# One core: eight first expert tiles in place of eleven, the last batch's routing spread between them, tables in pieces

## The chip, the core and the metric

One core of a Trainium2 chip. The time of a run is the device time of the whole program in microseconds. The kernel before took 530.09 us, the median of three runs (528.62 to 531.62). One more execution was profiled: 527.18 us, of which its span takes 525.4 us.

## What is computed

Four batches (B = 4) of 512 tokens of width 256 pass through one block. First comes a modulated layer norm and causal attention with 16 heads of 16, in which every head's scores are exponentiated against their row maxima; then a second modulated layer norm and a mixture of experts. The router picks the two best of eight experts for each token by softmax probability, and each expert computes

```
h   = layernorm(x) * (1 + cb) + sb
p   = softmax(h @ gate_w);  two best experts e, weights p[e]
y   = sum over the two  p[e] * (silu(h @ w1[e]) * (h @ w3[e])) @ w2[e]     # 256 -> 512 -> 256
out = x + gb * y
```

The kernel computes the experts only for the tokens that chose them, so the rows that a matmul sees depend on the data.

## The kernel before, in words

All of it is one program for five engines, written by hand. `attention_steps` (L107) makes one list of steps; every engine's program loops over this list and does its own share of each step, so the list sets the order of work in every queue, SyncE's transfers (`SP`) and GpSimd's indirect transfers (`POOL`) too. The attention of the four batches goes by half batches (eight units, two groups of four heads in each). Steps of other work are spread between by times written out in `WHEN`.

**The last steps of a batch** ("back" steps, `back_steps`, L100) go row block by row block (128 tokens, four to a batch): z_rows turns the attention's sums and divides them, z_cols turns them back, out_rows multiplies with Wo (`wog`, scaled for the batch by GpSimd at the batch's first z_rows, L780) and adds the residual, norm2 is the second norm, h2_cols turns it, router multiplies with gate_w. TensorE fills one of two `misc` banks in turn, and ScalarE (z_cols, h2_cols, router) or VectorE (z_rows, out_rows) empties it. After the back steps come **gate** and **choose** 0 to 3 on VectorE (softmax and the two best), **rank** (TensorE counts earlier tokens of the same expert, VectorE writes positions `pos_i`), and eight **scatter** steps (L811), in which GpSimd stores the rows of a batch into `routed_dram`, a region for each expert.

**The experts** run as 39 tiles (`TILES`) of 128 rows of one expert. Which expert and which rows a tile has stands in `table`, which VectorE works out on one partition from the counts: `counts` (L1250) and `table` (L1263, `entries` L1222). The tiles stand in three parts: FIRST = 11 tiles from the tokens of the first three batches, MIDDLE = 14, and LAST = 14. The first and middle parts add their rows into `sum_dram`; the last part adds into `out` after `sum_dram` was copied there (L533, L745). `fill` (L624) stores null rows behind the end of each region, so that a tile's tail adds nothing. A tile k is three steps:

- `tile`: TensorE multiplies with w1 (16 matmuls into `mx[0]`, L976) and turns the rows of tile k+1 (L968). ScalarE takes the silu (L830). SyncE loads the rows of tile k+4 (`load_rows`, L518), GpSimd gathers gb of tile k+2 (L733).
- `tile_up`: TensorE multiplies with w3 (16 matmuls into `mx[1]`, L976). VectorE multiplies silu and up product (`gated`, L1290), then copies the turned rows of tile k+1 out of PSUM into the one buffer `xg_cols` (`rows_out`, L1284). ScalarE copies the w1 and w3 of tile k+2 to `up_w` (L916).
- `tile_down`: TensorE multiplies tile k-1 with w2 (8 matmuls, L986). VectorE scales the result (`y_out`, L1306), and GpSimd adds the rows in memory by an indirect transfer (L747).

At tile 0 SyncE waits for table 0, for the scatters of three batches and for z_rows of the third batch, then loads tiles 0 to 3. VectorE waits for the weights, table 0 and the last value sums, copies the weights of tiles 0 and 1 (`first_weights`, L1293), then the rows of tile 0. Loads of tile 11 and later wait for all scatters, the second table and the fill (L519). The last batch's back steps begin ahead of tile 0 with three, and the rest stand in pairs between the parts of tiles 0 to 3; its routing follows, one step in each gap:

```python
    route = [[("gate", b)], [("choose", b, 0)], [("choose", b, 1)], [("choose", b, 2)], [("choose", b, 3)],
             [("counts", 1), ("rank", b)], scatters(b)[:TT], [("table", 1)], scatters(b)[TT:], [("fill",)], [("table", 2)]]
    beside = [back[n:n + 2] for n in range(3, len(back), 2)] + route
    tiles = back[:3]
```

`own` on VectorE gives an instruction a semaphore and waits for it before the next one. The program is one `nc.Block()` (L491), at whose end every engine drains and meets the others.

## Time and profile before

| | us |
|---|---|
| median of 3 runs (lowest, highest) | 530.09 (528.62, 531.62) |
| profiled execution | 527.18 |
| its span | 525.4 |
| TensorE matmuls busy | 475.8 (91%) |
| VectorE busy | 281.1 (54%) |
| ScalarE busy | 255.4 (49%) |
| GpSimd busy | 219.2 (42%) |

The profile is of one execution. Times in its views are us from the start of the span. PE is TensorE's matmuls, DVE VectorE, ACT ScalarE, POOL GpSimd, SP SyncE; an engine's name with q is its queue (sequencer). In a timeline each line has the start, the time taken, engine, line of the kernel, operation, out<-in, shape and count, and in brackets how long the engine stood idle before it and what released it. The chain of waits is the chain of work that ended last, each piece followed back to what released it. PEclk is the granted clock of TensorE as a share of 2.4 GHz: 1.00 is 2.4 GHz, 0.50 is 1.2 GHz.

### The profile page before, as it was taken

The numbers are of one execution on the slowest core, as the hardware profiler recorded it, in microseconds if no ns is written. First come the engines' busy times: TensorE is split into PE (matmuls) and PEld (weight loads), VectorE is DVE, ScalarE is ACT, GpSimd is POOL, SyncE is SP. The second block draws the span as 40 slices with busy tenths as digits, with TensorE's granted clock in tenths as the row PEclk, the third lists the DMA queues.
The fourth block names the chain that finished last, engine by engine and source line by source line (L and its number), as shares of the span: only waits on it lengthen the run. The fifth ranks groups of instructions, "written<-read, shape, count | busy, mean of one in ns | idle before, by whom it ended". The sixth has DMA issues, their size and how long they took to land.

```text
span 525.4 us, 9987 instructions
## 1 busy us (share of the span) xinstructions
PE 475.8 (91%) x3410; PEld 349.4 (67%) x3410; DVE 281.1 (54%) x823; ACT 255.4 (49%) x417; POOL 219.2 (42%) x240
## 2 busy tenths in 40 slices
PE   7977899999989989899868998699999999999991
PEld 5343443465545645355438897699999999999980
DVE  3688688668897678685634538723223232232220
ACT  3333567555666466647652473145444444454410
POOL 7161221114421672445155744754543543355521
PEclk9999999999999999899897999799999999999996
DMA  8690619450520727187953244654344346454321
GB/s 285 193 240 7 182 47 265 140 167 16 166 64 1 231 66 190 42 276 252 317 183 85 52 83 100 135 95 76 73 72 73 69 76 141 126 88 86 62 30 20
DMA packets 40548, 63.98 MB, mean 122 GB/s; under 512 B 4647, under 2 KB 31471, under 8 KB 38931
## 3 DMA queue, kind: packets, MB, share of 16 engines
q1 hardware_dynamic: 31475, 48.87, 30.8%
q0 software_dynamic: 9024, 14.47, 16.1%
q8 instruction: 28, 0.46, 0.4%
q14 instruction: 21, 0.17, 0.1%
HBM read 44.05 MB, written 21.38 MB: 125 GB/s over the span
## 4 chain that ended last, share of the span: by engine, by line
PE 68%; DVE 15%; DMA 5%; issue 4%; POOL 3%; ACT 3%; SPq 1%; POOLq 0%; DVEq 0%; ACTq 0%
PE mx L976 27%; PE st L986 12%; PE pv L1098 5%; PE misc L1028 5%; PE mx L1049 4%; PE st L1081 3%; DVE mx L1381 3%; DMA arena<-split_dram 2%; DVE row_max L1385 2%; PE misc L1020 2%; PE misc L1120 2%; DMA split_dram<-arena 2%; PE st L968 2%; PE misc L1132 1%; PE st L1085 1%
## 5 line engine op out<-in xcount | busy, mean ns | idle before, releaser
L976 PE MATMUL mx<-arena 128*128 128x128 f32 x1248 | 155.6, 279 | 7.1 <-DVE arena L1284 7.1
L976 PEld LDWEIGHTS mx<-arena 128*128 128x128 f32 x1248 | 151.3, 195 | 9.7 <-DVE arena L1284 7.9
L883 ACT ACTIVATE arena<-st 128x512 f32<-128x512 f32 (+1 forms) x176 | 92.5, 555 | 53.7 <-PE st L1085 52.4
L916 ACT ACTIVATE arena<-arena 128x2048 f32 x37 | 70.7, 1912 | 52.6 <-PE mx L976 52.6
L1290 DVE TENSOR_TENSOR arena<-arena,mx 128x512 f32<-128x512 f32 x39 | 26.8, 688 | 113.1 <-PE mx L976 113.1
L1381 DVE CUSTOM_DVE_ANT_0 mx<-mx,max_mask 128x384 f32<-128x384 f32 (+1 forms) x128 | 78.3, 637 | 11.4 <-PE mx L1049 11.0
L1049 PE MATMUL mx<-arena 96*128 96x128 bf16 (+3 forms) x256 | 63.8, 303 | 13.4 <-DVE row_max L1381 5.8
L986 PE MATMUL st<-arena 128*128 x312 | 74.1, 380 | 1.5 <-DVE arena L1306 0.9
L747 POOL DMA_INDIRECT sum_dram<-arena x25 | 39.7, 1589 | 62.3 <-DVE arena L1306 58.5
L1081 PE MATMUL st<-arena 99*128 99x512 bf16 (+3 forms) x256 | 62.9, 305 | 0.5 <-ACT arena L883 0.3
L986 PEld LDWEIGHTS st<-arena 128*128 128x128 f32 x312 | 56.3, 190 | 8.0 <-issue 2.0
L830 ACT ACTIVATE arena<-mx 128x512 f32<-128x512 f32 x39 | 23.3, 597 | 76.2 <-PE mx L976 76.2
L1049 PEld LDWEIGHTS mx<-arena 96*128 96x128 bf16 x256 | 21.7, 99 | 50.6 <-DVE row_max L1381 21.2
L1098 PE MATMUL pv<-arena 128*32 128x128 f32 (+3 forms) x512 | 47.9, 455 | 0.1
L733 POOL DMA_INDIRECT arena<-gb_dram,arena x39 | 39.6, 1014 | 16.0 <-issue 11.4
L1085 PE MATMUL st<-identb,causal 128*128 128x128 bf16 (+2 forms) x176 | 43.6, 247 | 0.0
L763 POOL TENSOR_TENSOR arena<-arena 128x512 bf16<-128x512 f32 x15 | 17.3, 1157 | 62.0 <-ACT arena L859 62.0
L811 POOL DMA_INDIRECT routed_dram<-h2x,pos_i x32 | 31.8, 994 | 22.0 <-DVE pos_i L1469 13.5
L1081 PEld LDWEIGHTS st<-arena 99*128 99x128 bf16 x256 | 23.7, 101 | 22.6 <-ACT arena L883 9.4
L747 POOL DMA_INDIRECT out<-arena x14 | 22.0, 1574 | 39.6 <-DVE arena L1306 16.4
L1385 DVE TENSOR_REDUCE row_max<-mx 128x2 f32<-128x512 f32 (+1 forms) x48 | 32.1, 687 | 11.5 <-PE mx L1054 11.1
L1306 DVE SCALAR_TENSOR_TENSOR arena<-st,arena 128x256 f32<-128x256 f32 x39 | 18.9, 484 | 28.8 <-PE st L986 27.3
(194 smaller groups left out, 575.5 us busy)
## 6 DMA issues: line engine op xcount, KB each, us to landing
arena<-w SPq DMA_DIRECT2D x24, 512.0 KB, 8.2
arena<-split_dram SPq DMA_DIRECT2D x16, 384.0 KB, 5.0
split_dram<-arena SPq DMA_DIRECT2D x14, 384.0 KB, 2.5
arena<-routed_dram SPq DMA_DIRECT2D x39, 129.5 KB, 2.1
arena<-split_dram SPq DMA_DIRECT2D x16, 256.0 KB, 5.1
arena<-split_dram SPq DMA_DIRECT2D x16, 128.0 KB, 5.7
arena<-x SPq DMA_DIRECT2D x3, 512.0 KB, 8.3
arena<-wmod SPq DMA_DIRECT2D x3, 512.0 KB, 6.5
```

The lines of the kernel that those rows point to most:

```text
L733: pool.indirect_dma_start(out=gb_rows[k % GB_RING], out_offset=None, in_=gb_dram[:, :], in_offset=bass.IndirectOffsetOnAxis(ap=xg[k % XG_R ...
L747: pool.indirect_dma_start(out=sum_dram[:, :] if k < DIRECT else out.rearrange("b t d -> (b t) d"), out_offset=bass.IndirectOffsetOnAxis(ap ...
L883: act.activation(probs[k][:, h0:h0 + nh, :], src, ACT.Exp).then_inc(exp_done, 1)
L916: act.activation(up_w[k % 2].rearrange("p c j f -> p (c j f)"), arena[:, bass.ds(e * WCOLS, W2)], ACT.Copy).then_inc(up_w_ready, 1)
L976: ins = pe.matmul(bank[:, i * P:(i + 1) * P], up_w[k % 2][:, which, j, i * P:(i + 1) * P], xg_cols[:, j, :], start=(i == 0 and j == 0), st ...
L986: ins = pe.matmul(st[0][:, 0:D], hidden[k % 2][:, j, :], w, start=(j == 0), stop=(j == FK - 1))
L1049: ins = pe.matmul(bank[:, a * w:(a + 1) * w], qs[0:KS, h0 + a, i * P:(i + 1) * P], ks[0:KS, h0 + a, 0:w], start=(a == 0), stop=(nh == 1), ...
L1081: pe.matmul(st[s % ST][:, a * w:(a + 1) * w], ks[0:KB, h, k * P:(k + 1) * P], qs[0:KB, h, k * P:T], start=(a == 0), stop=False, skip_group ...
L1085: pe.matmul(diag, causal[:, :], identb[:, :].unsqueeze(1).to_broadcast([P, nh, P]), start=False, stop=True, skip_group_check=True).then_in ...
L1098: ins = pe.matmul(pv[32 * a:32 * a + 32, k * P:T], v_rows[b % 2][:, k, h, :], probs[k][:, a, :], start=(k == 0), stop=(k == TT - 1), skip_ ...
L1381: dve.tensor_tensor_reduce(mx[f % 2][:, 0:w], mx[f % 2][:, 0:w], max_mask[:, T - w:T], op0=ALU.add, op1=ALU.max, scale=1.0, scalar=NEG, ac ...
L1385: dve.tensor_reduce(row_max[:, u % 2, i, h0:h0 + nh], mx[f % 2][:, 0:nh * w].rearrange("p (h s) -> p h s", h=nh), AX_X, ALU.max).then_inc( ...
```

## The change

FIRST goes from 11 to 8 and LAST from 14 to 17, MIDDLE stays 14. The eight first tiles need only batches 0 and 1: their counts are taken behind batch 1, and the row loads of tile 0 wait for the scatters of two batches. No back step stands ahead of tile 0 any more; they go in triples between the parts of the tiles. In the routing, rank stands beside choose 3 and counts between the two halves of the scatters, and the tables are cut into five pieces with a gap for each (two for table 0). Loads of tile 8 and later are issued from tile 6 on. The running sum over the experts is one product with a triangle and one reduce in place of seven operations, and some operations are fused. The turned rows have two buffers; VectorE copies them in `tile`, ahead of the gated product, and TensorE waits by itself for silu and gated product of the tile before. `up_w` takes the place of the last stack of the scores, so VectorE's first weight copy waits for the last score instead of the last value sum, and rows 0 are copied between the two weight copies. GpSimd's drain at the end of the block is switched off.

```diff
-FIRST, LAST = 11, 14
+FIRST, LAST = 8, 17
+LATE = 2
+TAB = max(MIDDLE, LAST)
-                    spread(s, WHEN["first_tiles"], [("counts", 0), ("table", 0)])
+                    spread(s, WHEN["first_tiles"], [("counts", 0), ("table", 0, 0), ("table", 0, 1)])
-    route = [[("gate", b)], [("choose", b, 0)], [("choose", b, 1)], [("choose", b, 2)], [("choose", b, 3)],
-             [("counts", 1), ("rank", b)], scatters(b)[:TT], [("table", 1)], scatters(b)[TT:], [("fill",)], [("table", 2)]]
-    beside = [back[n:n + 2] for n in range(3, len(back), 2)] + route
-    tiles = back[:3]
+    route = [[("gate", b)], [("choose", b, 0)], [("choose", b, 1)], [("choose", b, 2)], [("choose", b, 3), ("rank", b)],
+             scatters(b)[:TT], [("counts", 1)], scatters(b)[TT:] + [("fill",)]]
+    route += [[("table", stage, part)] for stage in (1, 2) for part in range(5 - 2 * stage + stage // 2)]
+    beside = [back[n:n + 3] for n in range(0, len(back), 3)] + route
+    tiles = []
...
+def loads_at(tile):
+
+    def at(k):
+        return max(0, k - AHEAD if k < FIRST else max(k - AHEAD, FIRST - LATE))
+
+    return [k for k in range(TILES) if at(k) == tile]
...
-        xg_cols = scratch(D).rearrange("p (j t) -> p j t", j=DK)
+        up_w = [scratch(W2).rearrange("p (c j f) -> p c j f", c=2, j=DK) for _ in range(2)]
+        xg_cols = [scratch(D).rearrange("p (j t) -> p j t", j=DK) for _ in range(2)]
...
-        block = ctx.enter_context(nc.Block())
+        block = ctx.enter_context(nc.Block(no_gpsimd_drain=True))
...
-                            sp.wait_ge(scattered[i], 16 * 2 * (B - 1))
+                            sp.wait_ge(scattered[i], 16 * 2 * 2)
                         wait_filled(sp, ("z_rows", (B - 1) * TT - 1))
-                        for k in range(AHEAD):
-                            load_rows(k)
-                    if key[1] + AHEAD < TILES:
-                        load_rows(key[1] + AHEAD)
+                    for k in loads_at(key[1]):
+                        load_rows(k)
...
                 elif kind == "tile_up" and key[1] + 2 < TILES:
                     k = key[1] + 2
+                    if k == FIRST:
+                        act.wait_ge(table_ready, 2)
+                    if k == DIRECT:
+                        act.wait_ge(table_ready, 3)
...
                 pe.wait_ge(cols_copied, k + 1)
                 pe.wait_ge(up_w_ready, k + 1)
+                if k >= 1:
+                    pe.wait_ge(silu_done, k)
                 up(k, 0, gate_mm)
...
                 elif kind == "tile_up":
+                    if key[1] >= 1:
+                        pe.wait_ge(hidden_ready, key[1])
                     up(key[1], 1, up_mm)
...
-                    b = (B - 2, B - 1)[key[1]]
+                    b = (1, B - 1)[key[1]]
...
             def prefix(number):
 
-                own(dve.tensor_copy(ends[:, 0, :], number))
-                for n, d in enumerate((1, 2, 4)):
-                    own(dve.tensor_copy(ends[:, n + 1, 0:d], ends[:, n, 0:d]))
-                    own(dve.tensor_tensor(ends[:, n + 1, d:E], ends[:, n, d:E], ends[:, n, 0:E - d], ALU.add))
+                own(dve.tensor_tensor(summed[:, :, :], upto[:, :, :], number.unsqueeze(1).to_broadcast([1, E, E]), ALU.mult))
+                own(dve.tensor_reduce(ends[:, :], summed[:, :, :], AX_X, ALU.add))
...
+            def fill_table(stage, part):
+
+                if (stage, part) == (0, 0):
+                    passed(FIRST, ntile[:, :])
                     share(took[:, :], ntile[:, :], FIRST)
+                elif (stage, part) == (0, 1):
+                    entries(0, FIRST)
+                elif (stage, part) == (1, 0):
+                    prefix(ntile[:, :])
                     share(took_last[:, :], ntile[:, :], LAST)
                     own(dve.tensor_tensor(skipped[:, :], took[:, :], took_last[:, :], ALU.add))
                     own(dve.tensor_scalar(count_f[:, :], count_f[:, :], float(P - 1), None, ALU.add))
+                elif (stage, part) == (1, 1):
+
                     whole_tiles(nmiddle[:, :])
                     own(dve.tensor_tensor(nmiddle[:, :], nmiddle[:, :], skipped[:, :], ALU.subtract))
+                    passed(MIDDLE, nmiddle[:, :], skipped[:, :])
+                elif (stage, part) == (1, 2):
+                    entries(FIRST, MIDDLE, skipped[:, :])
+                elif (stage, part) == (2, 0):
+                    passed(LAST, took_last[:, :], took[:, :])
                 else:
+                    entries(DIRECT, LAST, took[:, :])
...
                 dve.wait_ge(xg_turned, k + 1)
-                dve.tensor_copy(xg_cols.rearrange("p j t -> p (j t)"), st[1][:, 0:D]).then_inc(cols_copied, 1)
+                if k >= 2:
+                    dve.wait_ge(up_mm, k - 1)
+                dve.tensor_copy(xg_cols[k % 2].rearrange("p j t -> p (j t)"), st[1][:, 0:D]).then_inc(cols_copied, 1)
...
                 if kind == "tile_up":
-                    tile(key[1])
+                    gated(key[1])
...
                         dve.wait_ge(table_ready, 1)
+                        dve.wait_ge(st_filled, SLOTS * GROUPS)
+                        first_weights(0)
                         dve.wait_ge(pv_done, 4 * GROUPS)
-                        for n in range(2):
-                            first_weights(n)
                         rows_out(0)
+                        first_weights(1)
+                    if key[1] + 1 < TILES:
+
+                        rows_out(key[1] + 1)
```

In the new file `passed` takes the two comparisons and `entries` the reduces and casts of the former `entries`.

## Rows read from the trace of the kernel before

**Rows 1.** The page: the span, and the row loads of the tiles (us to landing).
```profile
span 525.4 us, 9987 instructions
...
arena<-routed_dram SPq DMA_DIRECT2D x39, 129.5 KB, 2.1
```

**Rows 2.** The chain of waits in tile 8: start us, us, what.
```profile
340.00 1.78 PE mx L976 x16
341.79 0.22 PE st L968 x2
...
343.79 1.73 PE st L986 x8
```

**Rows 3.** TensorE's timeline where it stood, from 257 us to tile 7.
```profile
257.38 0.17 PE L1153 MATMUL misc<-chosen,earlier 128*128 128x8 bf16 x1 [0.89 <-DVE before L1453]
...
268.27 1.50 PE L1098 MATMUL pv<-arena 128*32 128x384 f32 x24
...
272.18 0.41 PE L1112 MATMUL misc<-ident,zn 128*128 128x128 f32 x2 [0.97 <-DVE zn L1399]
...
277.28 3.78 PE L976 MATMUL mx<-arena 128*128 128x128 f32 x16 [1.35 <-DVE arena L1284]
...
301.59 0.58 PE L1132 MATMUL misc<-gate_sb,h_cols 128*128 128x8 f32 x4 [0.51 <-ACT h_cols L898]
...
332.45 3.78 PE L976 MATMUL mx<-arena 128*128 128x128 f32 x16 [5.76 <-DVE arena L1284]
```

**Rows 4.** VectorE's timeline: first weight copies, positions, the middle table's first and last operations.
```profile
274.53 2.36 DVE L1296 COPY arena<-arena 128x2048 f32 x2 [0.76 <-issue]
...
323.77 0.17 DVE L1469 CAST pos_i<-pos_f 128x8 int32<-128x8 f32 x1
...
324.25 0.14 DVE L1217 TENSOR_TENSOR took_last<-ends,ntile 1x8 f32<-1x8 f32 x1
...
330.84 0.42 DVE L1247 CAST table<-tab_v 1x14 int32<-1x14 f32 x1
331.30 0.16 DVE L1248 CAST table<-tab_v 1x14 int32<-1x14 f32 x1
```

**Rows 5.** Closing records of two queues: duration ns min/median/max, first and last start.
```profile
L242 POOLq DRAIN  x1: 9231/9231/9231, 516.0 to 516.0; - x1
...
L242 SPq DRAIN  x1: 7/7/7, 520.1 to 520.1; - x1
```

**Rows 6.** The chain of waits: the register load, back steps, and tile 4's start.
```profile
273.43 0.05 DVEq L1326
...
288.78 0.44 PE misc L1106 x4
...
291.00 0.86 PE misc L1120 x4
291.86 0.22 PE misc L1112 x2
...
304.45 0.35 PE misc L1132 x4
...
309.03 1.78 PE mx L976 x16
```

**Rows 7.** GpSimd's timeline: the third batch's last scatter, one of the last batch.
```profile
269.15 0.96 POOL L811 DMA_INDIRECT routed_dram<-h2x,pos_i  x1 [0.30 <-issue]
...
330.33 0.96 POOL L811 DMA_INDIRECT routed_dram<-h2x,pos_i  x1 [0.30 <-issue]
```

**Rows 8.** Windows of 1 us: us, busy by engine (x), PEclk, DMA share, GB/s.
```profile
259.00:260.00 1.00, 1.00 (x8) 0.00 (x0) 0.83 (x7) 0.49 (x1) 0.00 (x0) 0.50 1.02 387
...
273.00:274.00 1.00, 0.02 (x1) 0.00 (x0) 0.68 (x2) 0.98 (x2) 0.00 (x0) 1.00 0.00 0
```

**Rows 9.** ScalarE's timeline: a weight copy in tile 2.
```profile
299.26 1.91 ACT L916 ACTIVATE arena<-arena 128x2048 f32 x1 [1.80 <-PE mx L976]
```

**Rows 10.** SyncE's queue: the loads of tiles 11 to 13, the first after the last scatters.
```profile
340.40 7.03 SPq L536 DMA_DIRECT2D arena<-routed_dram  x3
```

More of the change, by code:

```diff
@@ L304, in build @@
         gb_rows = [scratch(D) for _ in range(GB_RING)]
-        up_w = [scratch(W2).rearrange("p (c j f) -> p c j f", c=2, j=DK) for _ in range(2)]
         xs_late = sb("xs_late", [P, TT, D])
@@ L360, in build @@
         ntile = sb("ntile", [1, E])
-        ends = sb("ends", [1, 4, E])
+        ends = sb("ends", [1, E])
+        upto = sb("upto", [1, E, E])
+        summed = sb("summed", [1, E, E])
         took = sb("took", [1, E])
@@ L365, in build @@
         skipped = sb("skipped", [1, E])
[L366 to L369 removed]
+        tile_no = sb("tile_no", [1, TAB])
+        tab_a = sb("tab_a", [1, TAB, E])
+        tab_b = sb("tab_b", [1, TAB, E])
+        tab_v = sb("tab_v", [1, 3, TAB])
         table = sb("table", [1, 2, TILES], I32)
@@ L975, in up @@
                     for j in range(DK):
-                        ins = pe.matmul(bank[:, i * P:(i + 1) * P], up_w[k % 2][:, which, j, i * P:(i + 1) * P], xg_cols[:, j, :],
+                        ins = pe.matmul(bank[:, i * P:(i + 1) * P], up_w[k % 2][:, which, j, i * P:(i + 1) * P], xg_cols[k % 2][:, j, :],
                                         start=(i == 0 and j == 0), stop=(i == FK - 1 and j == DK - 1), skip_group_check=True)
@@ L1236, in entries @@
-                own(dve.tensor_reduce(tab_v[:, 1, 0:n], b, AX_X, ALU.add))
+                own(dve.tensor_tensor(tab_a[:, 0:n, :], tile_no[:, 0:n].unsqueeze(2).to_broadcast(wide),
+                                      ends[:, :].unsqueeze(1).to_broadcast(wide), ALU.is_ge))
+                own(dve.tensor_tensor(tab_b[:, 0:n, :], tab_a[:, 0:n, :], number.unsqueeze(1).to_broadcast(wide), ALU.mult))
+            def entries(to, n, start=None):
+                own(dve.tensor_reduce(tab_v[:, 0, 0:n], tab_a[:, 0:n, :], AX_X, ALU.add))
+                own(dve.tensor_reduce(tab_v[:, 1, 0:n], tab_b[:, 0:n, :], AX_X, ALU.add))
@@ L1241, in entries @@
-                own(dve.scalar_tensor_tensor(out=tab_v[:, 3, 0:n], in0=tab_v[:, 0, 0:n], scalar=float(REGION),
-                                             in1=tab_v[:, 2, 0:n], op0=ALU.mult, op1=ALU.add))
-                if start is not None:
-                    own(dve.tensor_scalar(tab_v[:, 3, 0:n], tab_v[:, 3, 0:n], float(NULL_ROW), None, ALU.min))
-                    own(dve.tensor_scalar(tab_v[:, 0, 0:n], tab_v[:, 0, 0:n], float(E - 1), None, ALU.min))
-                own(dve.tensor_copy(table[:, 0, to:to + n], tab_v[:, 0, 0:n]))
@@ L1307, in y_out @@
                                          in1=gb_rows[k % GB_RING], op0=ALU.mult, op1=ALU.mult).then_inc(y_copied, 1)
-            def tile(k):
-                gated(k)
-                if k + 1 < TILES:
-                    rows_out(k + 1)
             for key in STEPS:
```

45 lines of the change are left out of this document (16 added, 29 removed).

## The prediction

> **What bounds the kernel now.** I read the page first, then the chain of waits, then each engine's timeline around the places where the chain leaves TensorE, and the last records of the queues. The profiled execution took 527.18 us, its span is 525.4 us [rows 1], so 1.8 us lie around the span. From tile 8 on (340.0 us) the chain is TensorE alone: 1.78 + 0.22 + 1.79 + 1.73 = 5.52 us a tile [rows 2], 31 tiles long. Nothing of the change takes a matmul out of a tile, so that stretch only moves. Three places are left.
>
> **The start of the tiles.** The last value sum ends about 269.8; tile 0's first product starts at 277.28, at half speed: 3.78 us for 16 matmuls that take 1.78 later [rows 2, 3]. In between stand three steps of the last batch, the row loads, which wait for the third batch's scatters, and VectorE's two weight copies (2.36 us [rows 4]).
>
> **The table.** At tile 7 TensorE stands still for 5.76 us before the product at 332.45 and runs that one at 3.78 us [rows 3]. VectorE worked on the middle table in one piece from 324.25 to 331.46, ahead of tile 6's gated product and tile 7's rows [rows 4]. Before the change rows k+1 follow gated(k) on VectorE, and only one down product (1.73 us) covers both, so any long piece shows.
>
> **The end.** SyncE is through with its wait for the last store at 520.1; GpSimd's closing drain begins at 516.0 and takes 9.23 us, to 525.2 [rows 5].
>
> **The drain away.** What ends the span is then SyncE at 520.1 plus the barrier's 0.2: 525.4 - 520.3 = **5.1 us** less. Bounds: 0, if the launch itself waits as long for GpSimd's queues in the 1.8 us around the span; 5.1, since the last store must still land. I take 5.1, because the landing is seen by SyncE and the record lasts 5 us beyond it.
>
> **The start.** Row loads now need only batches 0 and 1, scattered long before, and table 0, written about 264; they land by 267. VectorE needs the last score (done where the last value sums begin, 268.3 [rows 3]), then the register load, 1.1 us (273.43 to 274.53 now [rows 4, 6]), then one copy of 1.2 us: 269.5 to 270.7; then rows 0 (0.4 us). That would start tile 0 at 271.05. But the eighth scatter is on GpSimd from 269.15 to 270.1 [rows 7], and a cast of 14 numbers on VectorE took 0.42 us, until the scatter at 330.33 ended, where its neighbour took 0.16 [rows 4, 7]. So I let the copy wait until 270.1: tile 0 at **271.7**, 5.6 us earlier. The sum without this hold is 0.65 us less. The Trainium skill, page "SBUF — State Buffer", section "SBUF: two separate sides", says that whichever of a two-port VectorE operation and a GpSimd operation starts first keeps the shared pair for its whole length; the 0.42 us above agree. By that rule the second weight copy would also hold tile 0's gathers, for up to 1.2 us, which eats the spare microsecond of wog below and leaves the sum as it is. I expect TensorE's clock to stay up over the 1.5 us without work before tile 0: at 273 it was still full, behind gaps of 0.8 and 0.97 us [rows 3, 8].
>
> **The last batch's steps** are not removed. The three that stood ahead go behind tile 0's product, and triples instead of pairs stand between the parts. TensorE's own work from tile 0 to tile 4: tile 0 without a down product 3.8, three tiles of 5.52, and four rows of 0.44 + 0.22 + 0.87 + 0.22 + 0.35 = 2.10 us (z_rows, z_cols, out_rows, h2_cols, which are two transposes like z_cols, router), 8.4 together [rows 2, 6]: 28.8 us. Gaps, going through the new order engine by engine: z_cols 12 right behind z_rows 12 waits for VectorE, 0.9 (0.97 now [rows 3]); z_rows 14 for its bank, 0.4; out_rows 13 for a copy that stands behind ScalarE's weight copy of 1.91 us [rows 9], 0.4; small ones 0.5; router 15, the last, whose columns stand behind such a copy, 1.9. Together 4.1, so tile 4 starts at 271.7 + 32.9 = **304.6**; now it is 309.03 [rows 6]. GpSimd's three gathers come before the fourth batch's wog product (some 6 us from 270.4, an estimate); out_rows 12 needs it at 277.5, so it is hidden by about a microsecond.
>
> **Rank moves next to choose.** At tile 4 TensorE has turned rows 5 and must wait in its queue for choose 3, which on VectorE stands behind rows 5: 0.4 + 1.0 + latency = 1.55 us of standing, then 0.25 of tiny matmuls. pos_i is ready 6.1 us after tile 4's start. Tile 5 starts 7.4 us after tile 4, at 312.0; tile 7 at 323.1.
>
> **Tables in pieces.** 35 serial operations in 7.2 us become pieces of 7 to 10 (0.19 us each, 0.29 the wide ones): at most 2.1 us. With two row buffers VectorE has 3.5 us from turned rows to their use, and 3.7 from up product to down product. All five pieces fit, so this stop and its slow product go: 5.76 + 2.0 us. The cover is the free VectorE of a tile (1.5 of 5.52 us used); without the second buffer each piece would show with all but 0.7 us.
>
> **What is late next: the rows of tile 8.** They need all scatters of the last batch. Now, from pos_i to the first load behind the scatters it is 323.94 to 340.40 = 16.5 us [rows 4, 10], with one store and one gather among eight scatters of 1.27 us; the new order puts the same ten on GpSimd, so again 16.5. Then 2.1 us of landing [rows 1]: the rows are there at 304.6 + 6.1 + 16.5 + 2.1 = 329.3. The fill's eight transfers and the middle table are earlier. Now those rows are for tile 11 and wanted at 354; in the new kernel TensorE wants them after tile 7's first product, at 323.1 + 1.8 = 324.9. It stands **4.4 us**, and the clock goes with it, 1.5 of the 2.0 us seen above. Tile 8 starts at 329.3 + 0.2 + 1.8 + 1.7 + 1.5 = **334.5** against 340.0: 5.5 us gained. Behind it all is as before: the store of the sums is again six tiles behind the first direct one, and three tiles more or less in either region cost TensorE the same.
>
> **Sum:** 5.5 + 5.1 = 10.6 us; 527.18 becomes 516.6. The profiled execution is 2.9 below the median of the runs, 530.09; that gives 519.5.
>
> **Rivals.**
> A (my forecast, 0.48): **519.5**.
> B, no stand for tile 8 (0.19): scatters and fill are through by 324.9. For it: its gathers and stores may be taken later than I think. Against: 16.5 us once measured. It gives back 4.4 + 1.5: **513.6**.
> C, the clock (0.17): short stands, 1.5 us before tile 0, 1.55 at rank, the gaps of the triples, bring it down. For it: after 0.89 us at 257.38, in loosely filled work, it was 0.50 at 259 [rows 3, 8]. Against: it stayed full over the gaps ahead of 273. Two falls of 2 us: **523.5**. The Trainium skill, page "TensorE: Matmul & The Clock Gate", section "A second HAM failure mode: psum-queue depth-cycling", tells of a kernel whose clock swings from short idle times between groups of matmuls; here only the loosely filled stretch shows it.
> D, the drain is not what ends the execution (0.09): the change does not do what it says, and the time goes outside the span: **524.6**.
> E, slower (0.07 for reaching no gain): the last batch's twelve copies on ScalarE (z_cols, h2_cols, router) each stand behind a weight copy of 1.91 us [rows 9], and TensorE, with triples in its queue and no spare step to do, shows each. That is 22.9 us in place of the 2.3 counted, 20.6 more: **540**. It cancels the gain from seven copies in full and is slower by 0.5% from nine. For it: two such waits in my sum, and one shows now, 0.51 us at 301.59 [rows 3]. Against: the four rows run interleaved, and most copies find ScalarE free.
>
> **Numbers.** A measurement of this kernel can tell about 0.5% (2.65 us) from no change. Faster by more: A, B, C, D and none of E, less 0.03 for C and D together: 0.90. Within: 0.06. Slower: 0.04. The range goes from just below B to a little beyond D: 513.0 to 525.5; that leaves out E, C and D together, and anything below B.
>
> **What would show it.** Right: a last record of GpSimd's queue without 9 us; tile 0 near 271.7; no VectorE piece over 2.1 us and none named as releaser of a product; TensorE waiting for a row load once, at tile 8, about 4 us. Wrong: tile 8 starts more than 3 us from 334.5 after 271.7, tile 4 later than 308 (gaps or clock), or the time around the span grown by 5.

## The result and the profile after

| | before | after |
|---|---|---|
| median of 20 runs each (lowest, highest), us | 529.6 (525.57, 531.62) | 525.69 (519.34, 531.46) |
| ratio, 95% interval | | 0.990 (0.9869 to 0.993) |
| profiled execution, us | 527.18 | 528.28 |
| its span, us | 525.4 | 526.5 |
| TensorE busy, us | 475.8 | 480.3 |

By the ratio the change makes the kernel faster by 1.0%, some 5 us, where 2.0% (10.6 us) was forecast. The ratio leaves out the slow runs, six of the 20 of after that lie more than 1.5% above its fastest and none of before; by all 20 runs of each the medians differ by 3.9 us, 0.7%. The median of after, 525.69 us, lies just above the forecast's range (513.0 to 525.5), and 0.990 of before's median, 524.3 us, just inside it. The profiled execution of after is one of its longer ones, longer even than that of before, so the two spans say nothing of the gain. What can be compared is the stages inside them. The attention of all four batches is the same code in all kernels here; it ends with the last value sums. The span falls into three parts at that end and at the start of tile 8:

| us | last value sums end | from there to tile 0 | to tile 4 | to tile 8 | tile 8 to the span's end | span |
|---|---|---|---|---|---|---|
| before | 269.8 | 7.5 | 39.1 | 70.1 | 185.6 | 525.4 |
| after | 273.0 | 3.3 | 42.0 | 72.7 | 180.7 | 526.5 |
| forecast | 269.8 | 1.9 | 34.8 | 64.7 | 180.3 | 514.8 |

(Each start is that of the tile's first product in TensorE's timeline, minus the end of the product `pv` with 24 matmuls. The forecast's are 271.7, 304.6 and 334.5 minus 269.8; its span is 525.4 - 10.6, and its last part 514.8 - 334.5.) The last part came as forecast, 4.8 us shorter. The middle, where 5.4 us were to be gained, is 2.6 us longer in this execution. The first part says nothing of the change: it was between 267.8 and 274.3 us in the fourteen profiles of this study, with stretches of half clock at other places in each.

The page of after, with the line on the clock, and what bounds it:

```profile
span 526.5 us, 9998 instructions
...
PE 480.3 (91%) x3410; PEld 352.3 (67%) x3410; DVE 280.8 (53%) x795; ACT 255.1 (48%) x417; POOL 219.0 (42%) x240
...
PEclk8887999999999989899996999999999999999999
```

TensorE's timeline of after, where it stood, to be read against [rows 3]:

```profile
271.55 1.50 PE L1115 MATMUL pv<-arena 128*32 128x384 f32 x24
274.93 0.41 PE L983 MATMUL st<-ident,arena 128*128 128x128 f32 x2 [1.87 <-DMA arena<-routed_dram]
276.36 3.78 PE L991 MATMUL mx<-arena 128*128 128x128 f32 x16 [1.03 <-DVE arena L1310]
...
282.32 0.66 PE L1129 MATMUL misc<-ident,zn 128*128 128x128 f32 x2 [0.90 <-DVE zn L1423]
...
283.63 2.94 PE L991 MATMUL mx<-arena 128*128 128x128 f32 x16
...
288.98 1.10 PE L1137 MATMUL misc<-wog,zn_cols 128*128 128x256 f32 x4 [0.38 <-ACT zn_cols L905]
...
306.79 0.58 PE L1149 MATMUL misc<-gate_sb,h_cols 128*128 128x8 f32 x4 [1.91 <-ACT h_cols L909]
...
318.79 0.17 PE L1172 MATMUL misc<-chosen,earlier 128*128 128x8 bf16 x1 [1.55 <-DVE before L1477]
...
340.43 0.69 PE L983 MATMUL st<-ident,arena 128*128 128x128 f32 x2 [4.75 <-DMA arena<-routed_dram]
340.91 3.30 PE L991 MATMUL mx<-arena 128*128 128x128 f32 x16
```

The 5.76 us before tile 7's product are gone. In their place stand the waits that the forecast named: 0.9 at z_cols, 1.91 at the last router, 1.55 at rank, 4.75 for the rows of tile 8. And there is something that the forecast did not have: the first two products of the tiles take 3.78 and 2.94 us where 1.95 is usual. The windows (the granted clock is the column after the five engines) tell that this is the clock:

```profile
272.00:290.00 18.00, 13.52 (x85) 11.62 (x78) 7.75 (x15) 5.56 (x8) 8.16 (x9) 0.72 0.43 107
290.00:310.00 20.00, 17.33 (x130) 16.00 (x128) 7.56 (x20) 10.00 (x19) 11.62 (x17) 1.00 0.23 54
```

The kernel before lost it at tile 0 as well, 3.78 us at 277.28 [rows 3]; the forecast had counted on its staying up in the new order.

The chain of waits between 261 and 277 shows why tile 0 comes at 3.3 and not at 1.9:

```profile
261.58 11.86 DMA arena<-w
273.44 0.04 DVEq L1346
...
276.36 3.78 PE mx L991 x16
```

The last weights land at 273.44, 0.4 us behind the last value sums, and VectorE begins with the register load ahead of its first copy only then. The last transfer of them takes 11.86 us from issue to landing, with the DMA engines full (their share was 1.03 from 262 to 272). The row loads ahead of tile 0 were late too: issued at 269.63, landed at 274.9, 5.3 us where [rows 1] has 2.1. They did not set the start in this execution: the chain goes through the weights, and VectorE copied the turned rows at 275.91, when its weight copy was done.

### The profile page after: what moved, and what is told of

Read it like the earlier page. It is cut to its first block, busy times and chain, and to the rows that moved or that the text cites. A ratio compares the mean times of both kernels' runs of the same rounds, so it can differ in the third digit from the quotient of the medians.

```text
span 526.5 us, 9998 instructions
## 1 busy us (share of the span) xinstructions
PE 480.3 (91%) x3410; PEld 352.3 (67%) x3410; DVE 280.8 (53%) x795; ACT 255.1 (48%) x417; POOL 219.0 (42%) x240
## 4 chain that ended last, share of the span: by engine, by line
PE 67%; DVE 12%; DMA 9%; issue 4%; ACT 3%; SPq 3%; POOL 1%; DVEq 0%; ACTq 0%; POOLq 0%
PE mx L991 26%; PE st L1001 12%; PE misc L1045 5%; PE mx L1066 5%; PE pv L1115 4%; DVE mx L1405 3%; PE st L1098 3%; DMA arena<-w 2%; DMA arena<-split_dram 2%; PE misc L1137 2%; PE misc L1037 2%; PE st L983 2%; DMA split_dram<-arena 2%; DVE row_max L1409 2%; DMA arena<-wk 1%
## 5 line engine op out<-in xcount | busy, mean ns | idle before, releaser
L1066 PE MATMUL mx<-arena 96*128 96x128 bf16 (+3 forms) x256 | 66.0, 314 | 12.1 <-DVE row_max L1405 5.4
L1098 PE MATMUL st<-arena 99*128 99x512 bf16 (+3 forms) x256 | 62.8, 305 | 0.5 <-ACT arena L894 0.3
L758 POOL DMA_INDIRECT sum_dram<-arena x22 | 35.0, 1589 | 52.2 <-DVE arena L1332 47.9
L841 ACT ACTIVATE arena<-mx 128x512 f32<-128x512 f32 x39 | 23.3, 597 | 64.6 <-PE mx L991 64.6
L758 POOL DMA_INDIRECT out<-arena x17 | 26.8, 1575 | 47.7 <-DVE arena L1332 24.5
L744 POOL DMA_INDIRECT arena<-gb_dram,arena x39 | 39.5, 1012 | 15.8 <-issue 11.7
L1310 DVE COPY arena<-st 128x256 f32<-128x256 f32 x39 | 16.5, 424 | 53.2 <-PE st L983 53.2
```

The costliest lines, as they stand in the source:

```text
L744: pool.indirect_dma_start(out=gb_rows[k % GB_RING], out_offset=None, in_=gb_dram[:, :], in_offset=bass.IndirectOffsetOnAxis(ap=xg[k % XG_R ...
L758: pool.indirect_dma_start(out=sum_dram[:, :] if k < DIRECT else out.rearrange("b t d -> (b t) d"), out_offset=bass.IndirectOffsetOnAxis(ap ...
L1066: ins = pe.matmul(bank[:, a * w:(a + 1) * w], qs[0:KS, h0 + a, i * P:(i + 1) * P], ks[0:KS, h0 + a, 0:w], start=(a == 0), stop=(nh == 1), ...
L1098: pe.matmul(st[s % ST][:, a * w:(a + 1) * w], ks[0:KB, h, k * P:(k + 1) * P], qs[0:KB, h, k * P:T], start=(a == 0), stop=False, skip_group ...
```

## The experiments

Every ratio is against the kernel before, timed on the same chip beside it. The diffs are against the changed kernel, except the first. The offsets in the text (tile 8 at 68.6) are us from the end of the last value sums, as in the table.

### The drain alone, and the order alone

First the kernel before with the new end:

```diff
-        block = ctx.enter_context(nc.Block())
+        block = ctx.enter_context(nc.Block(no_gpsimd_drain=True))
```

> The kernel before with GpSimd's closing drain off and nothing else. Theory (the drain ends the span): 5.1 us less, 524.5 us beside 529.6, and the last record of the span within 0.5 us of SyncE's last landing; the time around the span stays 1.8 us. Rival (the launch waits for GpSimd's queues anyway): the span loses 5 us and the time does not move, so that the time around the span grows to 7 us.

Measured: 522.39 us against 530.94, 0.9858 (0.9819 to 0.9896). Closing records of the queues (ns, and start):

```profile
L242 SPq DRAIN  x1: 7/7/7, 519.3 to 519.3; - x1
...
L242 POOLq EVENT_SEMAPHORE  x2: 17/17/17, 519.4 to 519.4; - x2
```

GpSimd's record of 9.23 us [rows 5] is gone, all queues close at 519.4, and the span ends at 519.5. Around the span lie 1.8 us as before (521.26 - 519.5), so nothing was moved outside it: the rival that the drain does not end the execution is false. Tile 8 to the end takes 180.85 us in place of 185.56, 4.7 less. The interval by the times, 5.5 to 9.6 us, lies a little above that. The lowest of the six times is 4.9 us under the lowest of before (521.08, 526.02) and the highest 5.4 under the highest (526.39, 531.80), so a part of the interval may be how the six fell within that spread; these runs don't settle it.

Then the changed kernel with the old end, all else of the change kept:

```diff
-        block = ctx.enter_context(nc.Block(no_gpsimd_drain=True))
+        block = ctx.enter_context(nc.Block())
```

> The changed kernel with the drain on again. Theory: 4.5 to 5.1 us more than the changed kernel's 525.7, so 530.5, no faster than the kernel before: the drain then is the whole measured gain. Rival (the order of the tiles brings 5 us too, and the chip-wide half-speed stretches hide it): 4.5 us or less above 525.7, and 2 to 3 us below the kernel before.

Measured: 530.62 against 530.94, 1.0027 (0.9995 to 1.0059). **The whole reordering gains nothing in the time**: its share lies between 0.05% faster and 0.6% slower. What the change gains is the drain. (That stretches at half clock are chip-wide, as the rival has it, no run of one core shows.) Tile 8 to the end takes 185.9. This profile has full clock at tile 0, where that of after had not:

```profile
271.44 2.05 PE L991 MATMUL mx<-arena 128*128 128x128 f32 x16 [1.52 <-DVE arena L1310]
...
297.91 0.60 PE L1149 MATMUL misc<-gate_sb,h_cols 128*128 128x8 f32 x4 [1.90 <-ACT h_cols L909]
298.82 3.42 PE L1001 MATMUL st<-arena 128*128 x8 [0.31 <-issue]
...
332.95 0.69 PE L983 MATMUL st<-ident,arena 128*128 128x128 f32 x2 [4.75 <-DMA arena<-routed_dram]
333.44 3.12 PE L991 MATMUL mx<-arena 128*128 128x128 f32 x16
```

Tile 0 starts at 1.95 where 1.9 was forecast, with its product at full clock. Tile 4 comes at 38.1 (34.8), tile 8 at 68.6 (64.7). It is not wholly undisturbed: the down product behind the last router ran at 3.42 us in place of 1.99. So even this execution gains only 1.5 us at tile 8, and the profiled one of after loses 2.6.

### The wait for the rows of tile 8

Three ways to shorten it. First, the eight scatters of the last batch together, with counts and fill behind them, in place of two halves with a gap's work between:

```diff
-             scatters(b)[:TT], [("counts", 1)], scatters(b)[TT:] + [("fill",)]]
+             scatters(b), [("counts", 1)], [("fill",)]]
```

> The changed kernel with all eight scatters of the last batch in one gap and counts behind them, so that no store and no gather of the tiles (1.9 + 1.3 us) stands between them on GpSimd. Theory (tile 8's rows are late because GpSimd's queue is): the rows come 3.2 us earlier, TensorE's stand ahead of turned rows 8 falls from 4.75 to about 1.5 us and its clock stays up, 3 to 5 us less in all. Rival (the fill's eight transfers or the table end that wait): counts and fill come no earlier, so the stand stays above 4 us and the time is the same.

Measured: 519.05 against 530.94, 0.9801 (0.9766 to 0.9836), where the change itself has 0.990 (0.9869 to 0.993). Tile 8 at 65.3.

```profile
297.37 3.67 PE L1001 MATMUL st<-arena 128*128 x8 [0.35 <-issue]
...
330.18 0.44 PE L983 MATMUL st<-ident,arena 128*128 128x128 f32 x2 [3.16 <-DMA arena<-routed_dram]
```

The stand is 3.16 us instead of 4.75, and the product behind it ran at full clock (1.95), where after has 3.30: 1.6 and 1.35 us. SyncE's waits say what is next:

```profile
SPq L536 <- DMA routed_dram<-h2x,pos_i: 1.8, 1, 1.8
SPq L537 <- DMA routed_dram<-null_rows: 0.8, 1, 0.8
```

The scatters came 2.5 us earlier for SyncE (1.8 us of waiting in place of 4.3), but now the null rows of the fill, issued a gap later, end last. So the fill was moved into the gap of the scatters:

```diff
-             scatters(b)[:TT], [("counts", 1)], scatters(b)[TT:] + [("fill",)]]
+             scatters(b) + [("counts", 1), ("fill",)]]
```

> As the run with the scatters together, and counts and fill in the same gap, 1.8 us ahead of where they were. Theory (there the stand of 3.16 us ahead of turned rows 8 ended with the fill's null rows, 1.6 us behind the scatters): the stand falls to 1.5 to 1.7 us, ended by the scatters, and tile 8 starts 63.5 us behind the last value sums in place of 65.3 where the start is undisturbed. Rival (the scatters alone set it): the stand stays at 3 us.

Measured: 523.25 against 530.63, 0.9854 (0.981 to 0.9897).

```profile
340.38 0.69 PE L983 MATMUL st<-ident,arena 128*128 128x128 f32 x2 [2.56 <-DMA arena<-routed_dram]
```

The stand went to 2.56 us, not further: SyncE still waits 2.3 us for scatters and 0.3 for null rows. The time is not better than with the fill a gap later. The profiled execution had the clock low at tile 0, as that of after, and tile 8 came at 72.5. This kernel has its scatters together too, and its interval overlaps both that of the run before it and that of the change. So neither whether the earlier fill helps nor how much the scatters together bring by themselves (1.0% by one run, 0.5% by the other) is settled.

The third way turns the matter round: what does the earlier limit of eight tiles bring at all? With eleven first tiles, as before, and everything else of the change:

```diff
-FIRST, LAST = 8, 17
+FIRST, LAST = 11, 14
...
-                            sp.wait_ge(scattered[i], 16 * 2 * 2)
+                            sp.wait_ge(scattered[i], 16 * 2 * 3)
...
-                    b = (1, B - 1)[key[1]]
+                    b = (B - 2, B - 1)[key[1]]
```

> The changed kernel with eleven first tiles from three batches and fourteen last ones again; order, pieces, buffers and drain stay as changed. Theory (two batches buy an early tile 0 and sell it again at tile 8): tile 0 starts about 6.5 us behind the last value sums in place of 1.9 to 3.3, its product at half speed, but no stand ahead of turned rows 8; tile 8 starts 68 to 70 us behind the last value sums, as with eight (68.6), and the time is within 1.5 us of the changed kernel's 525.7. Rival (the early start counts): 4 to 5 us slower than the changed kernel. Other rival (the stand counts): 4 us faster.

Measured: 523.33 against 530.32, 0.9884 (0.9835 to 0.9933), the same as with eight.

```profile
279.29 0.66 PE L983 MATMUL st<-ident,arena 128*128 128x128 f32 x2 [6.92 <-DMA arena<-routed_dram]
```

```profile
273.32 2.55 DMA routed_dram<-h2x,pos_i
...
277.03 2.13 DMA arena<-routed_dram
```

The stand moved: 6.92 us ahead of tile 0, none at tile 8, which came at 69.0. The chain there (second block) is eight scatters of GpSimd, one each 1.26 us, until the last lands at 275.87, then the row load of 2.13. Eleven tiles wait at the front for the third batch's scatters, eight wait at the back for the fourth batch's. Both times it is GpSimd's queue that is behind the wait, and moving the wait from one place to the other does not pay.

### The second buffer and the table's pieces

`rows_out` after the gated product again, the pieces and both buffers kept. In this order the second buffer has nothing to do: the gated product of tile k waits for the last product that reads the rows of tile k, and only then are the rows of tile k+1 copied. So it stands for the kernel without the second buffer.

```diff
                 if kind == "tile_up":
                     gated(key[1])
+                    if key[1] + 1 < TILES:
+                        rows_out(key[1] + 1)
...
                         first_weights(1)
-                    if key[1] + 1 < TILES:
-
-                        rows_out(key[1] + 1)
```

> The changed kernel with the turned rows copied behind the gated product again (the two buffers and all pieces stay). Theory of the prediction (without the new order each piece of the table shows with all but 0.7 us): five new stands of TensorE of 0.6 to 1.4 us at tiles 5 and 6, partly paid by a shorter stand at tile 8. Rival (the pieces alone do it, since each has a gap to itself, and VectorE has 3.8 us from a tile's start to its gated product): no new stand, the 1.55 us ahead of the last rank shrinks since choose 3 no longer stands behind rows 5, and the time is the same or up to 1.5 us less.

Measured: 526.85 against 530.32, 0.9888 (0.9848 to 0.9928): no difference from the change. One new stand is in the trace, and it is short:

```profile
333.77 2.05 PE L991 MATMUL mx<-arena 128*128 128x128 f32 x16 [0.64 <-DVE arena L1310]
```

The rank stand is 1.31 in place of 1.55 and that of tile 8 3.97 in place of 4.75, so what is lost here was in part taken off there. The prediction's claim that without the second buffer each piece shows with all but 0.7 us is wrong: of the pieces, which take 1.4 to 2.4 us, one shows, with 0.64 us.

Then the other way round, the order kept and each table in one gap:

```diff
-    route += [[("table", stage, part)] for stage in (1, 2) for part in range(5 - 2 * stage + stage // 2)]
+    route += [[("table", stage, part) for part in range(5 - 2 * stage + stage // 2)] for stage in (1, 2)]
```

> The changed kernel with the middle table's three pieces in one gap and the last table's two in the next; both buffers and the new order stay. Theory (the rows of tile 8 are the limit, so the pieces buy nothing that arrives): new stands of 2 to 3 us at tiles 6 and 7, the stand ahead of turned rows 8 shorter by as much, tile 8 and the time where they were, within 1 us. Rival (the pieces are what removed the old stop of 5.76 us): tile 8 later by 2 to 3 us, and the time with it.

Measured: 523.87 against 530.32, 0.9882 (0.9836 to 0.9928): again the same as the change.

```profile
333.99 1.99 PE L1001 MATMUL st<-arena 128*128 x8 [1.32 <-DVE arena L1332]
...
337.29 2.05 PE L991 MATMUL mx<-arena 128*128 128x128 f32 x16 [1.32 <-DVE arena L1310]
...
340.71 0.44 PE L983 MATMUL st<-ident,arena 128*128 128x128 f32 x2 [1.37 <-DMA arena<-routed_dram]
```

The table shows with two stands of 1.32 us, but TensorE would have stood for the rows of tile 8 anyway: that stand is 1.37 in place of 4.75. The three sum to 4.0 us. The rows landed 25.1 us behind tile 4's start, as in after (25.4). Cutting the table buys nothing while those rows are the limit, and this is where the 5.76 us of before went: into a wait that stood behind it.

### The start, and the clock

VectorE's first copies wait for the last landed weights. Here they wait for those of experts 1, 2, 3 and 5 alone (besides the one that was loaded early), and ScalarE's first copy waits for the rest. It leans on the tiles' experts: tiles 0 and 1 must be of the ones waited for.

```diff
-                    load_weights(e, last_w_loaded)
+                    load_weights(e, last_w_loaded if e in (1, 2, 3, 5) else rest_w_loaded)
...
-                        dve.wait_ge(last_w_loaded, 16 * 3 * (E - EARLY))
+                        dve.wait_ge(last_w_loaded, 16 * 3 * 4)
...
+                    if k == 2:
+                        act.wait_ge(rest_w_loaded, 16 * 3 * 3)
                     act.wait_ge(up_mm, k - 1)
```

> The changed kernel with VectorE's first two weight copies waiting for the weights of experts 0, 1, 2, 3 and 5 only, and ScalarE's first copy for the rest (it leans on tiles 0 and 1 being of those experts, as they are with these inputs). Theory (where tile 0 starts late, the last weights have not landed): tile 0 starts 1.3 to 1.9 us behind the last value sums in every execution, the clock stays up there, and the slow runs of the changed kernel go: median 2 to 3 us less, 523. Rival (the row loads are as late as the weights, since they share the DMA engines): TensorE's wait moves to turned rows 0 and the time stays.

Measured: 524.19 against 530.32, 0.9893 (0.9858 to 0.9929). Tile 0 starts at 2.1 with its product at full clock (2.05 us), and tile 8 at 69.1, but the time is that of the change. In the chain a row load of 4.41 us has taken the weights' place:

```profile
267.80 4.41 DMA arena<-routed_dram
```

It is the same DMA engines, one transfer later. This split moves the limit of the start and does not remove it.

Matmuls of no use were put into the stands, to hold the clock up: 8 and 4 of them around the turning of rows 0, 6 ahead of rank, 16 ahead of the rows of tile 8.

```diff
                     b = key[1]
+                    if b == B - 1:
+                        keep_busy(6)
                     pe.wait_ge(chosen_ready, b + 1)
...
+                    keep_busy(8)
                     turn_rows(0)
+                    keep_busy(4)
...
+                if k + 1 == FIRST:
+                    keep_busy(BUSY)
                 if k + 1 < TILES:
                     turn_rows(k + 1)
```

> The changed kernel with matmuls of no use (512 columns into a PSUM bank that the tiles don't use) where TensorE stands: 8 and 4 around turned rows 0, 6 ahead of the last rank, 16 ahead of turned rows 8. Theory (the clock is what the start lost: 3.78 and 2.94 us for products of 1.79): the granted clock stays at 1.00 from 270 us to tile 9, tile 0's first product takes 1.8 us, the second too, the one behind rows 8 as well: 3 to 5 us less. Rival (the stands end by the same other engines, and only they count): the products are faster and what follows waits as long, under 1 us less.

Measured: 522.26 against 530.94, 0.984 (0.9808 to 0.9871). From 262 to 340 us the granted clock is 1.00 throughout:

```profile
262.00:340.00 78.00, 69.30 (x536) 54.90 (x535) 41.40 (x158) 36.18 (x56) 43.94 (x47) 1.00 0.50 133
```

and tile 8 is at 68.6 in an execution whose weights were late (tile 0 at 3.7), where after had 72.7 from tile 0 at 3.3. By the times it is 0.6% below the change, with intervals that just touch.

Next the largest gap by itself. The last router's columns stand behind a weight copy of ScalarE (1.91 us); here, on top of the scatters of the run before, it gets a gap of its own:

```diff
-    beside = [back[n:n + 3] for n in range(0, len(back), 3)] + route
+    beside = [back[n:n + 3] for n in range(0, len(back) - 3, 3)] + [back[-3:-1], back[-1:]] + route
```

> As the run before this one, with the last router in a gap of its own, behind tile 1's down product in place of ahead of it; the routing starts one gap later. Theory: TensorE's stand of 1.90 us ahead of that router goes, with the clock's fall behind it, and tile 4 starts 2 to 4 us earlier (34 to 36 us behind the last value sums); half of it is given back at tile 8, since the gap more puts choose and the scatters 1.8 us later against the tiles: 1 to 2 us less in all. Rival (the last batch's chain to the rows of tile 8 is what counts, and it does not get shorter): the stand ahead of rows 8 grows by what the start gained, and the time stays.

Measured: 527.65 against 530.63, 0.996 (0.9923 to 0.9998). It is slower by 1% than the kernel with the early fill, which it was built on and timed beside (0.9854).

```profile
315.16 0.17 PE L1172 MATMUL misc<-chosen,earlier 128*128 128x8 bf16 x1 [1.86 <-DVE before L1477]
...
316.15 3.50 PE L1001 MATMUL st<-arena 128*128 x8 [0.65 <-issue]
...
337.36 0.69 PE L983 MATMUL st<-ident,arena 128*128 128x128 f32 x2 [4.77 <-DMA arena<-routed_dram]
```

The router's stand is gone, and tile 4 starts at 36.9, earlier than in any other kernel here. But routing is a gap later, the rank stand became 1.86 us and its clock fell behind it (3.50), and the rows of tile 8 are late by 4.77 again, with the clock down after them. Tile 8 is at 71.5.

### The parts that paid, together

Scatters, counts and fill in one gap, and matmuls of no use at four stands: as above at rows 0, 7 ahead of the last router, 6 ahead of rank, 6 ahead of the rows of tile 8.

> The same with the first weight copies waiting for all experts again. Theory: tile 0 between 1.5 and 3.7 us behind the last value sums, as the last weights land, and 1 us more than the run before this one in the median, 516 to 518. Rival (weights and row loads are late together): no difference.

Measured: 515.79 us (515.33 to 517.73, 6 runs) against 530.63, 0.9731 (0.9692 to 0.9769). It has the lowest median of the study. The same kernel without the matmuls of no use is the one with the early fill, timed beside it: 0.9854 (0.981 to 0.9897). So they bring 1.2% there.

```profile
271.14 2.05 PE L992 MATMUL mx<-arena 128*128 128x128 f32 x16 [0.25 <-DVE arena L1319]
...
297.60 0.58 PE L1156 MATMUL misc<-gate_sb,h_cols 128*128 128x8 f32 x4 [0.39 <-ACT h_cols L910]
...
309.48 0.18 PE L1181 MATMUL misc<-chosen,earlier 128*128 128x8 bf16 x1 [0.17 <-DVE before L1486]
...
328.60 0.44 PE L984 MATMUL st<-ident,arena 128*128 128x128 f32 x2 [0.92 <-DMA arena<-routed_dram]
```

Tile 8 starts at 64.6. The brackets are short because the matmuls of no use fill them. What they take does not come back as time, since TensorE would have waited; what is saved is the clock, which is 1.00 from 262 to 340. The chain into tile 0 still begins with the weights:

```profile
256.33 11.94 DMA arena<-w
```

The same with the weights split as above:

> Fill and scatters early, matmuls of no use where TensorE stands (8 and 4 around rows 0, 7 ahead of the last router, 6 ahead of rank, 6 ahead of rows 8), and the first weight copies waiting for five experts only. Theory: no half-speed stretch from the last value sums to the end, tile 0 at 1.5 to 2 us, tile 4 at 37.5, tile 8 at 62 to 63 us behind the last value sums; the median at 515 to 517, below all others. Rival (tile 8 hangs on rows alone): tile 8 at 65 us and 519, like the scatters together.

Measured: 517.85 against 530.63, 0.9752 (0.9701 to 0.9803). Tile 8 at 64.2 is not told from 64.6, and nor are the times. The split is not worth its condition on the experts.

## Why the prediction's direction was right and its size was not

The direction came from the drain alone. The prediction had two parts, 5.1 us from the drain and 5.5 us from the order; the first came and the second did not, so the direction would have missed without the drain. One of the prediction's own signs of being wrong came too: from tile 0 to tile 8 it took 66.7 us with the drain kept and 69.4 after, against 62.8 forecast, more than 3 us off.

**The drain (5.1 us): right.** In the two pairs that differ by nothing else the last part is 4.7 us (before) and 5.2 us (changed kernel) shorter without it. In all kernels without it that part takes 180.6 to 181.4 us, against 185.6 and 185.9 in the two that have it. Nothing came back around the span.

**The start (tile 0 at +1.9, 5.6 us earlier): one term too many and one missing.** Tile 0 came at 1.95 with the drain kept, at 3.3 after, and at 1.3 with the scatters together. The last is the forecast's sum without the hold by GpSimd (271.05 - 269.8 = 1.25), and no such hold shows there. VectorE's line is first, GpSimd's behind it:

```profile
268.35 1.23 DVE L1322 COPY arena<-arena 128x2048 f32 x1 [5.72 <-issue]
```

```profile
268.03 1.67 POOL L822 DMA_INDIRECT routed_dram<-h2x,pos_i  x1 [0.30 <-issue]
```

The copy began inside the scatter's record and took its usual 1.23 us; it was the scatter that took 1.67 us in place of 0.96. In after the copy that began at 274.53, inside a scatter's record from 274.00 to 274.96, took 1.45 us, 0.22 more. So the term of 0.65 us was 0 and 0.22. That the drain-kept profile came out at 1.95 all the same is luck: the term that was missing stood in its place, the landing of the last weights.

```profile
257.06 11.68 DMA arena<-w
```

They landed at 268.74 there, 0.7 us ahead of the last value sums' end, and at 273.44 after, 0.4 behind it; the register load and the copy follow at once, 1.1 us later as counted. Before, VectorE came to its register load only at 273.43 [rows 6], with three steps ahead of it. The new order wants the weights from the last score on, 268.3 in before, some 5 us earlier and right where they land: the last of them was issued at 257.33 in before, and landings there took up to 11.7 us, which makes some 269.0 (an estimate). The row loads were forecast to land by 267, 2.8 us ahead of the last value sums' end; in after they were issued 3.4 us ahead of it and landed 1.9 behind it, after 5.3 us.

The other direction of the port, the gathers held by the copies, shows with the drain kept:

```profile
271.31 1.22 DVE L1322 COPY arena<-arena 128x2048 f32 x1
```

```profile
270.42 2.22 POOL L744 DMA_INDIRECT arena<-gb_dram,arena  x1 [0.57 <-issue]
...
272.95 0.96 POOL L744 DMA_INDIRECT arena<-gb_dram,arena  x1 [0.30 <-issue]
```

The gather of tile 0 came while VectorE copied weights, from 269.83 to 271.06 and again from 271.31 to 272.53, and took 2.22 us, to 272.64, where the next took 0.96: 1.26 us of delay, where the prediction had up to 1.2. The rule that the prediction cited for it, from the Trainium skill's page "SBUF — State Buffer", section "SBUF: two separate sides", lets whichever of the two operations starts first keep the shared pair of ports for its whole length. The trace agrees that one waits for the other. Which one waits does not follow from the starts of the records: both GpSimd's gather at 270.42 and its scatter at 268.03 began ahead of a copy that took its usual 1.22 or 1.23 us, and it was they that were drawn out.

**From tile 0 to tile 4 (32.9 us): the step that failed.** With the drain kept it took 36.2 us (38.1 - 1.95), after 38.7. Three things are in it.
- The gaps were listed well, one by one: 0.9, 0.38, 0.30, 1.91 against 0.9, 0.4, small ones, 1.9. But a stand costs more than its bracket. The matmuls on either side no longer overlap with a neighbour: the four transposes of z_rows take 0.66 in the timeline and not 0.44, the four matmuls with `wog` 1.10 and not 0.87. That is 0.2 us at each of eight stands, the one ahead of tile 0's product among them, some 1.7 us. (It is what remains of the 36.2 us beside the 28.8 of work, 4.2 of gaps and 1.4 of clock, not measured by itself.)
- The clock. With the drain kept, the product behind the last router's stand took 3.42 us in place of 1.99, 1.4 more. With scatters together it took 3.67. In after it stayed up there and was down at the start instead: from tile 0's first product to tile 1's it took 13.8 us (276.36 to 290.14), with the drain kept 9.8 (271.44 to 281.26), so 4.0 more. This is rival C, given a chance of 0.17 as a thing apart; the clock fell in one place or another, in some at both, in every profile of the new order without matmuls of no use, and belonged in the sum. The Trainium skill, page "TensorE: Matmul & The Clock Gate", section "A second HAM failure mode: psum-queue depth-cycling", tells of a clock that swings with short idle times between groups of matmuls. These rows agree, and the two kernels with matmuls of no use whose clock is given above, with no fall left between 262 and 340 us, bear it out.
- The rest, 0.1 to 0.2 us, is in small stands.

So the term that failed is the one for the gaps, 4.1 us: it counted the bare stands (4.2 measured) and put at nothing what they cost beside, 1.7 us of tails and 1.4 to 4.0 us of clock.

**Rank and tiles 4 to 8 (29.9 us): right.** The rank stand is 1.55 as forecast; from tile 4 to tile 8 it took 30.5 and 30.7. The rows of tile 8 stood for 4.75 (4.4) and the product behind took 3.12 and 3.30 (1.5 forecast more than 1.8). From the end of `pos_i` to the first load it is 17.1 us, 16.5 forecast. So rival B, no stand there, is false.

**The tables (no piece shows): right, but the reason was not, and it gained nothing.** The pieces take 1.4 to 2.4 us (at most 2.1 forecast), and none is named as a releaser. The cover was put down to the second buffer; with the old order, in which that buffer is idle, one piece shows, with 0.64 us. And the table in one piece costs no time, as the stand for the rows of tile 8 takes its place.

**Rival E** (ScalarE's copies behind weight copies, each shown) is false: TensorE waited for long for one of the twelve (1.91 us), and for two others 0.38 and 0.24.

**The sum.** Forecast at tile 8: 64.7. Measured with the drain kept 68.6: 1.7 of stands' tails, 1.4 of clock at the router, 0.6 of tiles 4 to 8, 0.2 of small stands and start. In after, 72.7, it is 1.4 of a start behind the weights, 1.7 of tails, 4.0 of clock, 0.8 of tiles 4 to 8 and 0.1. Before had 70.1, so the order gains 1.5 or loses 2.6 by the execution, and the times say zero (1.0027, 0.9995 to 1.0059). The gain that the forecast took from the order was there where it was taken, at tile 0 (4.2 to 5.6 us earlier) and at the table; it was given back within 70 us, to a wait behind GpSimd's scatters, to the stands of the triples and to the clock.

What stays open: why the drain alone measures 0.9858 when its stage explains 0.991; how much of the gain of the last kernels is the scatters; and why one execution loses the clock at tile 0, another at the router and a third at both. The profiles show the level after each stand, not what decides between them.

## What to carry to other kernels

When a wait goes, find the next one behind the same queue before counting the gain: here a stop of 5.76 us became one of 4.75, behind GpSimd's scatters, and neither eight tiles in place of eleven nor the table's pieces paid in front of it (0.9884 and 0.9882 without them, 0.990 with). Whether they pay with the scatters together no run tells. Count a new short stand of TensorE with its tail and with a fall of the clock, and where a stand can't be removed try a few matmuls of no use in it: they took one kernel here from 0.985 to 0.973. And time a change of many parts with its plainest part alone: one argument at the end of the block was the whole measured gain of this one.

## What the runs showed of the hardware

- GpSimd's drain at the end of a block has a record of 9.23 us [rows 5] and lengthens the span by 4.7 us in one pair of kernels and 5.2 in the other.
- The same stand of TensorE is followed by the full clock in one execution and by half of it in another. Behind 1.9 us at the last router eight matmuls took 1.99 us in after and with eleven first tiles, and 3.42 to 3.77 in six other profiles. Ahead of the rows of tile 8 the clock fell behind 4.75, 3.97 and 2.56 us, and not behind 3.16. It did not fall behind 1.55 us at rank, but did behind 1.86 and 0.65 there, one gap later in the routing. At the start it was down behind 1.87 and 1.03 us with one short group between, and up behind 1.52.
- Row loads took 5.3 us to land beside the loads of weights and 2.1 without them; moving the weights out of the way left a row load of 4.41 in the chain.
- A gather of GpSimd took 2.22 us under two weight copies of VectorE, 0.96 without. A copy that began 0.53 us into a scatter's record took 1.45 us, 1.23 without; one that began 0.32 us into it took 1.23, and the scatter 1.67 in place of 0.96. So the record of a scatter does not show when it is in the way.
